# Five grouped row-sum tiles, shorter folds, and product, scaling and gate sum first in each step

## The diff under test

In the first sweep five tiles instead of four have their row sums taken on TensorE (11 are folded), every second folded tile is folded a third time instead of every fourth, and the row sums are turned, with a semaphore of their own, ahead of the turned maxima. The third fold halves what VectorE adds up. The H convolution of the next image runs its 14 taps in five steps from step 15, no longer in six from step 14. The last image has six slots for scaled units instead of four, from step 8 instead of 12, and VectorE takes the sum of every fourth unit from 9 instead of every third from 12. In each step of the second sweep, ScalarE scales before it normalises, VectorE takes the product before the maxima, and TensorE adds up the gates before the channel sums.

```diff
--- before.py
+++ after.py
@@ -55,9 +55,11 @@
     BANDS = 3 * 2 * TAPS
     FLIPS = -(-BANDS // 4)
     IDENTS = 11
-    GROUP = (1, 5, 9, 13)
+    GROUP = (1, 4, 7, 10, 13)
     FOLDED = [k for k in range(TILES) if k not in GROUP]
-    GROUPED = UNITS // len(GROUP)
+    GROUPED = (8, 6, 6, 6, 6)
+    COPIES = {GROUP[1] + 1: (0, 1), GROUP[3] + 1: (2, 3), GROUP[4] + 2: (4,)}
+    assert sum(GROUPED) == UNITS
     WIDE = TPX // P
     SLICES = P // ROWS
     MASK_AT = (TILES - 1) * ROWS
@@ -84,16 +86,16 @@
     S_ROWS.update({step: 0 if part == UP else GROUPS // 2 for step, part in FIRST_S.items()})
     assert all(s >= 4 * g - 4 for s, g in S_ROWS.items() if g)
     POOLS_BACK, POOLS = min(S_MAX) + 1, range(11, 14)
-    H_CONV = {14 + n: range(2 * TAPS * n // 6, 2 * TAPS * (n + 1) // 6) for n in range(6)}
+    H_CONV = {15 + n: range(2 * TAPS * n // 5, 2 * TAPS * (n + 1) // 5) for n in range(5)}
     H_SIGMOID = max(H_CONV) + 1
     FILL = UNITS - LEAD
     ON_POOL = (1, 5, 15, 19, 23)
     assert max(STACK_NEW) < UNITS and min(POOLS) > min(S_MAX) and min(EARLY) > max(SIGMOID) - UNITS
 
 
-    TAIL = 12
-    DVE_ADDS = range(TAIL, 2 * TILES, 3)
-    assert TAIL % 4 == 0 and TAIL > UNITS - LEAD
+    TAIL, TAIL_SLOTS = 8, 6
+    DVE_ADDS = range(TAIL + 1, 2 * TILES, 4)
+    assert TAIL % 2 == 0 and TAIL > UNITS - LEAD + 1
 
     with ExitStack() as ctx:
         def sb(name, shape, dt=F32):
@@ -136,7 +138,7 @@
         folded = scaled[:, :, :].rearrange("p b (f r w) -> p b f r w", f=HALVES, w=W // 2)
         fold2 = cmax_b[:, :, :, :, :].rearrange("p f b r c -> p f (b r c)")
         folded2 = fold2.rearrange("p b (f r w) -> p b f r w", f=HALVES, w=W // 4)
-        grouped = normed[:, 0, 1, :].rearrange("p (t c) -> p t c", c=C)
+        grouped = [normed[:, 0, 1, t * C:(t + 1) * C] for t in range(4)] + [gates_sb[:, C:2 * C]]
         h_total = normed[:, 1, 1, TPX - C:TPX]
         square_junk = normed[:, 0, 0, :]
         hmax = normed[:, 1, 0, 0:HALVES * W].rearrange("p (f w) -> p f w", w=W)
@@ -188,6 +190,7 @@
         w_grouped = sem("w_grouped")
         grouped_out = sem("grouped_out")
         masked = sem("masked")
+        w_turned = sem("w_turned")
         h_added = sem("h_added")
         fold_used = sem("fold_used")
         h_summed = sem("h_summed")
@@ -251,8 +254,9 @@
 
         def scaled_unit(s, last):
 
-            if last and s >= TAIL and s % 4 >= 2:
-                return normed[:, 0, s % 2, :]
+            slot = (s - TAIL) % TAIL_SLOTS
+            if last and s >= TAIL and slot < 4:
+                return normed[:, slot // 2, slot % 2, :]
             return scaled[:, s % 2, :]
 
         def dve_adds(s):
@@ -285,10 +289,10 @@
 
         def third(i):
 
-            return i % 4 == 3
+            return i % 2 == 0
 
         def thirds(n, i):
-            return n * (len(FOLDED) // 4) + i // 4
+            return n * ((len(FOLDED) + 1) // 2) + (i + 1) // 2
 
 
         OUT_ROWS = {UP: slice(0, H // 2), LOW: slice(H // 2, H)}
@@ -484,11 +488,11 @@
                         make_lines()
                     if first and i == 4:
                         pickers()
-                    if not first and i == 2:
+                    if not first and i == 4:
                         add_h(n - 1)
                     pool.wait_ge(loaded[k], 16 * (n + 1))
                     if not (first and i < 2):
-                        pool.wait_ge(fold_used, folds(n, i) - 1)
+                        pool.wait_ge(fold_used, folds(n, i) - (i > 0))
                     px = image[:, k].rearrange("p f (r w) -> p f r w", w=W)
                     pool.tensor_tensor(folded[:, b], px[:, :, :, 0:W // 2], px[:, :, :, W // 2:W],
                                        ALU.add).then_inc(fold_ready, 2 * HALVES if k - 1 in GROUP else HALVES)
@@ -589,11 +593,12 @@
                             act.wait_ge(squared, tile(n, k) * HALVES + f)
                         act.activation(square_junk, image[:, k, f, :], ACT.Square, bias=col(SHIFT, f),
                                        accum_out=squares[:, n, k, f:f + 1]).then_inc(squared, 1)
-                    if k in (GROUP[1] + 2, GROUP[3] + 2):
-                        half = int(k > GROUP[2])
-                        act.wait_ge(w_grouped, GROUPED * (n * len(GROUP) + 2 * half + 2))
-                        act.activation(grouped[:, 2 * half:2 * half + 2].rearrange("p t c -> p (t c)"),
-                                       turn_ps[:, half, :], ACT.Identity).then_inc(grouped_out, 1)
+                    if k in COPIES:
+                        first_t, last_t = COPIES[k][0], COPIES[k][-1]
+                        act.wait_ge(w_grouped, n * UNITS + sum(GROUPED[:last_t + 1]))
+                        to = grouped[4] if first_t == 4 else normed[:, 0, 1, first_t * C:(last_t + 1) * C]
+                        act.activation(to, turn_ps[:, first_t // 2 % 2, 0:len(COPIES[k]) * C], ACT.Identity
+                                       ).then_inc(grouped_out, 1)
                 act.wait_ge(h_maxed, n + 1)
                 for f in range(HALVES):
                     last = act.activation(hmax[:, f], hmax_raw[:, f], ACT.Identity, scale=col(SIGN, f))
@@ -673,8 +678,8 @@
             def scale(j, r, f, first=False, last=False):
 
                 s = 2 * r + f
-                before = s - 4 if last and s >= TAIL + 4 else s - 2
-                if last and s in (TAIL + 2, TAIL + 3):
+                before = s - TAIL_SLOTS if last and s >= TAIL + 4 else s - 2
+                if last and TAIL <= s < TAIL + 4:
 
                     act.wait_ge(c_maxed, tile(N, 0))
                     act.wait_ge(w_maxed, tile(N, 0))
@@ -721,8 +726,6 @@
                 for s in range(FILL if fill else 0, UNITS):
                     m, k, f = pooled_unit(j, s)
                     pooling = not (last and s + LEAD >= UNITS)
-                    if pooling:
-                        normalise(m, k, f, fill or (first and s + LEAD < UNITS), fill)
                     if goes(TURNED, s, fill, last):
                         csum_leaves(gate_image(j, TURNED[s]), TURNED[s], fill)
                     if goes(SIGMOID, s, fill, last):
@@ -733,6 +736,8 @@
                         scale(j, s // HALVES, s % HALVES, first, last)
                         if on_pool(s, last):
                             gates_to_sbuf(j, s, first)
+                    if pooling:
+                        normalise(m, k, f, fill or (first and s + LEAD < UNITS), fill)
                     if goes(TURNED, s, fill, last):
                         take_pools(gate_image(j, TURNED[s]), TURNED[s], fill)
                     if goes(STACK_OLD, s, fill, last):
@@ -782,7 +787,7 @@
                                 in1=gates_ps[:, f, :], op0=ALU.mult, op1=ALU.max)
                         op.then_inc(max_step, 1)
                     if not first and k == 0:
-                        dve.wait_ge(pools_turned, n)
+                        dve.wait_ge(w_turned, n)
                     if k not in GROUP:
                         i = FOLDED.index(k)
                         if third(i):
@@ -882,6 +887,8 @@
 
             def steps(j, fill=False, first=False, last=False):
                 for s in range(FILL if fill else 0, UNITS):
+                    if not fill and not on_pool(s, last):
+                        gate_unit(j, s // HALVES, s % HALVES, last)
                     u = s + LEAD - (s + LEAD + 1) % 2
                     pooling = u >= (UNITS if fill else 0) and not (last and u >= UNITS)
                     m, k = j + u // UNITS, u % UNITS // HALVES
@@ -889,8 +896,6 @@
                         wmax_tile(m, k, fill)
                     if pooling and u < s + LEAD:
                         cmax_tile(m, k, fill)
-                    if not fill and not on_pool(s, last):
-                        gate_unit(j, s // HALVES, s % HALVES, last)
                     if goes(C_TURNED, s, fill, last):
                         take_s_max(gate_image(j, C_TURNED[s]), C_TURNED[s], fill)
                     if last and s in DVE_ADDS:
@@ -932,29 +937,32 @@
                 if first:
                     pe.wait_ge(masked, 3)
                 for t, k in enumerate(GROUP):
-                    pe.wait_ge(grouped_out, 2 * n + t // 2 + 1)
-                    pe.matmul(csum_ps[:, C:2 * C], row_mask[:, MASK_AT - k * ROWS:MASK_AT - k * ROWS + P], grouped[:, t],
+                    pe.wait_ge(grouped_out, len(COPIES) * n + t // 2 + 1)
+                    pe.matmul(csum_ps[:, C:2 * C], row_mask[:, MASK_AT - k * ROWS:MASK_AT - k * ROWS + P], grouped[t],
                               start=t == 0, stop=False, skip_group_check=True)
-                pe.wait_ge(pools_ready, n + 1)
                 pe.wait_ge(fold_used, folds(n + 1, 0))
                 for f in range(HALVES):
-                    turn(csum_ps[:, f * P:(f + 1) * P], hmax[:, f], start=False)
+                    last = turn(csum_ps[:, C + f * P:C + (f + 1) * P], wsum[:, f], start=False)
```

(21 more changed lines are left out.)

## What the kernel has to compute

```python
def _zpool(z):
    return jnp.stack([z.max(axis=1), z.mean(axis=1)], axis=1)
def _gate(z, w, b):                       # 7x7 convolution, 2 channels to 1, then sigmoid
    return jax.nn.sigmoid(_conv7(_zpool(z), w, b))

mean = x.mean(axis=(0, 2, 3), keepdims=True)
var = x.var(axis=(0, 2, 3), keepdims=True)
x_norm = (x - mean) * jax.lax.rsqrt(var + EPS)
x_norm = x_norm * bn_w.reshape(1, -1, 1, 1) + bn_b.reshape(1, -1, 1, 1)
x1 = jnp.transpose(x_norm, (0, 2, 1, 3))
o1 = jnp.transpose(_gate(x1, wH, bH) * x1, (0, 2, 1, 3))
x2 = jnp.transpose(x_norm, (0, 3, 2, 1))
o2 = jnp.transpose(_gate(x2, wW, bW) * x2, (0, 3, 2, 1))
o3 = _gate(x_norm, wS, bS) * x_norm
out = (o1 + o2 + o3) / 3.0
return x + gamma * out
```

## The kernel as it stood

| | |
|---|---|
| measured, median of 3 | 2582.8 us (2582.32 to 2585.59) |
| profiled execution | 2578.75 us, span 2577.0 us |
| busy over the span | VectorE 95%, GpSimd 88%, ScalarE 81%, TensorE 75% |
| granted TensorE clock | 0.79 |
| HBM | 532.19 MB read, 276.34 MB written |
| first sweep, 100 to 760 us | 26 maxima over rows (two an image); VectorE waited 21.9 us for `csum_ps` (line 915) and 15.7 us for the folds (line 496) |
| GpSimd's folds, mean of one | 2381 ns (line 493), 1289 ns (line 496), 736 ns (line 500) |
| second sweep | GpSimd's sum (line 545) 2366 ns, VectorE's product (line 881) 1201 ns, ScalarE's scaling (line 689) 1236 ns |
| last 77 us | VectorE busy 60.92, GpSimd 54.82, DMA 54%, 212 GB/s |

### Profiler output for the unedited kernel

The page is one execution under the profiler, slowest core; times in us unless marked ns, Lnnn a source line. Parts: engine busy times, 40 slices in busy tenths (PEclk is TensorE's granted clock), DMA queues, the critical chain, the costliest instruction groups (busy, mean ns, idle before and its releaser), DMA issues.

```text
span 2577.0 us, 57264 instructions
## 1 busy us (share of the span) xinstructions
PE 1933.6 (75%) x20056; PEld 1360.1 (53%) x20056; DVE 2444.1 (95%) x1747; ACT 2092.2 (81%) x2538; POOL 2259.0 (88%) x1287
## 2 busy tenths in 40 slices
PE   6788788878877767777777677777677777777774
PEld 5788778878877434344444444444344444434441
DVE  7899999999998999999999999999999999999997
ACT  6788888888887688888888888888888888888774
POOL 8899999999997598988889889888898998988887
PEclk9889889889887787778677787777878767777775
DMA  9999999999990099999999999999999999999985
GB/s 336 409 399 363 355 329 357 353 340 348 354 355 18 18 323 329 320 318 325 321 325 323 320 323 320 319 318 320 317 324 328 327 323 324 323 313 330 310 308 217
DMA packets 254637, 810.74 MB, mean 315 GB/s; under 512 B 48378, under 2 KB 59940, under 8 KB 254500
## 3 DMA queue, kind: packets, MB, share of 16 engines
q1 hardware_dynamic: 251096, 802.33, 88.9%
q10 hardware_dynamic: 3404, 6.30, 0.6%
HBM read 532.19 MB, written 276.34 MB: 314 GB/s over the span
## 4 chain that ended last, share of the span: by engine, by line
issue 33%; POOL 28%; DMA 19%; ACT 8%; DVE 4%; PE 3%; SPq 2%; ACTq 1%; POOLq 1%; DVEq 0%
POOL image L545 21%; DMA out<-image 16%; ACT normed L590 6%; POOL gates_sb L539 4%; DMA image<-in_x 3%; PE csum_ps L936 1%; DVE wmax L854 1%; SPq L378 1%; DVE cmax_b L864 1%; DVE scaled L881 1%; ACTq L590 1%; POOL scaled L493 1%; POOL gate_ws L528 1%; POOL z_h L513 1%; POOL ws_parts L525 1%
## 5 line engine op out<-in xcount | busy, mean ns | idle before, releaser
L545 POOL TENSOR_TENSOR image<-image,scaled 128x1024 f32<-128x1024 f32 x424 | 999.7, 2366 | 180.0 <-DVE scaled L881 179.2
L633 ACT ACTIVATE normed<-image,small 128x1024 f32<-128x1024 f32 x512 | 631.6, 1235 | 150.8 <-DMA image<-in_x 107.1
L689 ACT ACTIVATE scaled<-image,small 128x1024 f32<-128x1024 f32 x502 | 620.4, 1236 | 125.0 <-POOL image L545 122.3
L590 ACT ACTIVATE normed<-image,small 128x1024 f32<-128x1024 f32 x512 | 589.3, 1151 | 75.7 <-issue 15.5
L854 DVE TENSOR_REDUCE wmax<-normed 128x16 f32<-128x2048 f32 x256 | 581.1, 2270 | 21.2 <-ACT normed L633 20.4
L864 DVE TRANSPOSE_TENSOR_REDUCE cmax_b<-normed 128x64 f32<-128x2048 f32 x256 | 588.9, 2301 | 0.0
L780 DVE SCALAR_TENSOR_TENSOR gates_ps<-image,small,gates_ps 128x1024 f32<-128x1024 f32 x480 | 587.1, 1280 | 0.0
L1003 PE MATMUL csum_ps<-normed,mean_strip 128*32 128x128 f32 x8192 | 419.0, 339 | 196.9 <-ACT normed L633 180.3
L881 DVE TENSOR_TENSOR scaled<-gates_ps,scaled 128x1024 f32<-128x1024 f32 x427 | 512.5, 1201 | 33.4 <-PE gates_ps L1127 17.4
L915 PE MATMUL conv_ps<-ident,image 128*128 128x128 f32 x4096 | 488.1, 282 | 26.0 <-ACT normed L606 14.7
L915 PEld LDWEIGHTS conv_ps<-ident,image 128*128 128x128 f32 x4096 | 474.9, 147 | 33.0 <-issue 27.5
(11 more groups left out here) (113 smaller groups left out, 1664.5 us busy)
## 6 DMA issues: line engine op xcount, KB each, us to landing
image<-in_x SPq DMA_DIRECT2D x256, 1024.0 KB, 7.5
out<-image SPq DMA_DIRECT2D x512, 512.0 KB, 5.2
image<-in_x SPq DMA_DIRECT2D x480, 512.0 KB, 5.0
kept_pools<-normed ACTq DMA_DIRECT2D x16, 384.0 KB, 3.8
z_h<-kept_pools SPq DMA_DIRECT2D x32, 128.0 KB, 3.7
pix<-via_s SPq DMA_DIRECT2D x240, 12.0 KB
bands<-via_lines SPq DMA_DIRECT2D x1, 2688.0 KB, 11.8
z_w<-kept_pools SPq DMA_DIRECT2D x16, 128.0 KB, 4.8
```

The costliest lines, as they stand in the source:

```text
L545: pool.tensor_tensor(image[:, r, f, :], image[:, r, f, :], product, ALU.add).then_inc(added, 1)
L590: act.activation(square_junk, image[:, k, f, :], ACT.Square, bias=col(SHIFT, f), accum_out=squares[:, n, k, f:f + 1]).then_inc(squared, 1)
L633: act.activation(normed[:, k % 2, f, :], image[:, k, f, :], ACT.Identity, scale=col(A, f), bias=col(D, f)).then_inc(normed_ready, 1)
L689: act.activation(scaled_unit(s, last), image[:, r, f, :], ACT.Identity, scale=col(A3, f), bias=col(D3, f)).then_inc(scaled_ready, 1)
```

## Timing with the edit

New time over old: 1.0238, so slower.

The changed kernel takes 2643.56 us (2642.9 to 2643.92) beside 2582.56 us of the kernel before: a ratio of 1.0238, 95% interval 1.022 to 1.0256. The profiled execution took 2642.9 us, its span 2641.1 us.

A forecast was written before the change was run, and what follows sets the result against it. VectorE was taken to limit the first sweep, with GpSimd close behind; in the second, VectorE worked 389.08 of 400 us and DMA was 96% busy. Gains of 24 + 2 + 6 + 2 = 34 us from 2582.8 gave 2549 us, between 2530 and 2570.

The forecast's parts named there:

- Fewer and shorter row sums: First sweep, VectorE: 11 row sums an image, 6 short, take 5.86 us against 7.34 us; 24 us less in 16 images.
- releasing them earlier: First sweep: row sums released earlier take up part of VectorE's 21.9 us wait for the turned pools; counted as 2 us.
- Two microseconds for the tail: Tail: six slots loosen the ring of scaling, product, sum, but GpSimd takes more sums; 2 us from the earlier start.
- The new order can only touch VectorE's 37.4 us of waits in 1400 us: Second sweep: no work removed; waits for gates and scaling shrink, those for normalised tiles stay or grow; 6 us gained.
- The strongest case for slower: Second sweep: normalising behind a waiting scaling starves maxima, delays stores 2 us per 100, 34 us: 2592 us; slower given 0.07.
- DMA at 96% leaves little: Second sweep: DMA is busy 96% of the time, so the new order was counted at only 6 us.

## Looking back

### Why the prediction was wrong

The prediction was 2549 us, 34 us less than before; measured were 2643.56 us, 61 us more.

1. *Fewer and shorter row sums, 24 us, and 2 us for releasing them earlier.* Right in size. The first sweep with the statistics ended 25.3 us sooner. An image of it took 49.4 us before, not the 48.7 us that the prediction gives, and 47.6 to 48.3 us after. That the waits for the turned pools would shrink was not right: they grew from 21.9 to 33.5 us, while 15.7 us of waits for GpSimd's folds went.
2. *Two microseconds for the tail.* Right in size: 3.2 us, with the orders put back too. Which part of the change to the tail gave them was not tried.
3. *The new order can only touch VectorE's 37.4 us of waits in 1400 us, worth 6 us.* This step failed, and it is where the miss comes from. I took the waits that were there as the bound of what an order can change, although an order can make new ones. With all three orders put back and the rest of the change kept, the kernel took 2548.8 us. That this is the time predicted is in part luck: the sum counted 28 us for the rest of the change, which gave 33 us (2581.5 us of the kernel before, timed beside it, to 2548.8 us), and a gain of 6 us for the orders, which cost 95 us (2548.8 to 2643.6 us). Between two kernels that differ in VectorE's order alone, 2550.8 us became 2643.2 us.

**The main cause** is that the product ahead of the maxima on VectorE puts the making of the gates on the path. Two units of 32 show it: with the maximum first again only in the two steps of an image that take the last maximum over channels of a half, the kernel took 2580.6 us, 63 us less. From the last maximum of a half image, TensorE turns it (1.97 us), runs the W convolution (3.26 us) and sums the next gates (1.03 us), 6.2 us in all; behind that come the S convolution (3.26 us) and the sigmoids, which stand ahead of scaling on ScalarE. With the maxima first, VectorE has 7.84 us of its own work between that maximum and the product that needs those gates; with the product first it has 4.43 us. It has lost a product and a maximum of slack at each of the two W convolutions of an image, and a third wait of 1.7 us follows behind the S convolution of the upper half. ScalarE's wait ahead of the sigmoids was 91.4 us in 1400, and 0.5 us with the three orders put back. When the convolutions of that chain were cut to 3 of 7 taps, the kernel with the new orders fell from 2643.6 to 2566.9 us, and the one with the old orders stayed where it was (2548.8 and 2548.1 us). It is the whole chain that binds, and not the gate sum's place in it: with the gate sums issued ahead of the convolutions, the product's waits for gates fell from 63.3 to 4.9 us in 1400, its waits for the scaling, which stands behind the sigmoids, rose from 5.6 to 60.3 us, and the kernel took 2643.6 us as before.

By the Trainium skill ("PSUM — Partial Sum Buffer", Engine vs sequencer instructions) the queues of ScalarE, VectorE and GpSimd are strictly first in, first out, and matmuls start and complete in program order. The trace agrees for TensorE: the gate sum started at 1517.86 us, straight behind the convolution issued before it, and in the kernel that issues it ahead of the convolution it started at 1517.91 us and the convolution at 1518.87 us.

4. *The strongest case for slower: normalising behind a scaling that waits for GpSimd, 2592 us (34 us lost and 24 us gained make 2592.8).* The side was right and the path was not. ScalarE's order by itself moved nothing while the product came first (2643.6 us with it, 2643.2 us without). It cost 295 us only with the maxima first: 2845.5 us beside 2550.8 us, with 243 us of waits for normalised tiles in 1400. The 36 us of such waits in the changed kernel do remain when the chain is cut (37 us), and part of the last 19 us between 2566.9 and 2548.1 us may be theirs; no run prices them alone, and the cause of these 19 us stays open.

5. *DMA at 96% leaves little.* It never came to that: DMA fell to 90%, which I read as a sign of the lost time and no cause. ScalarE's normalising waited 94.4 us in 1400 for loads before, and in the changed kernel the profile shows no such wait.

Where TensorE's clock comes in: the W convolution's 28 matmuls took 3.26 us at a granted clock of 0.50, the lower level (1.2 GHz), and 1.75 us at 1.00, the upper (2.4 GHz). In the changed kernel nearly every such run took 3 us or more, behind 0.8 to 1.3 us in which TensorE had waited for the maximum that it was to turn; in the kernel before 13 of 31 took 1.75 to 1.8 us, and most of the others 2.1 to 3.1 us. The Trainium skill ("TensorE: Matmul & The Clock Gate", What's actually happening) has a gate that passes half or all of the clock by how busy the engine has been; the two durations stand at 1.86 to 1, near its ratio. The length of the run is paid in full once the slack is gone: in the kernel with ScalarE's order put back, the run of the lower half took 3.26, 2.84 or 2.42 us in different images, and the product behind it waited 1.6, 0.9 or 0.5 us. The clock is not the cause by itself, for with all orders put back ten of the same runs took 3.26 us too, and products waited 0.7 us for gates in 1400 in all; and with the chain cut to 3 of 7 taps the mean granted clock of the second sweep stayed at 0.69, against 0.70 with all taps, while the time fell by 77 us. How much of the 95 us a full clock would give back was not tried.

### What to carry to other kernels

Before an order on a busy engine is changed, ask which of its results others turn into something that this engine needs back, and count its own instructions between the two: that is the slack, and small waits before the change are no bound on it. When one wait is removed and another of the same length appears further along, suspect that the chain behind both is what binds; cutting the chain's own work, with the old order as a control, told this here in two runs. Orders on several engines belong together: beside the changed kernel, VectorE's order put back alone gave +202 us, ScalarE's alone 0, and both together -93 us.

### What was not expected of the hardware

A change of order on another engine went with another granted clock of TensorE. Over the same 14428 matmuls of the second sweep up to the last maximum, the mean was 0.75 with TensorE's order alone new, 0.72 with VectorE's new as well, and 0.70 with ScalarE's new too. In the last of these the W convolution took 3.26 us where 1.75 us is its time at the upper level. Orders are not all that moves it: with all three old orders the mean was 0.75 before the change and 0.73 with the rest of the change in place.

Three kernels that all take the product first on VectorE, with different orders on ScalarE and TensorE and different waits on VectorE, came out at 2643.56, 2643.15 and 2643.55 us. What holds them to the same time was not tested.
